# Seven rotating chunk loads in place of one whole-image load, and wider planned spacing of convolution and query, in a four-layer image network

**Trace summary.** How to read it: one execution, slowest core, us unless ns; L and a number is a source line. 1 busy time by engine, 2 the same in 40 slices (tenths; PEclk the granted TensorE clock), 3 DMA queues, 4 the chain that set the end, 5 groups by cost and what they waited for, 6 DMA issues and landing times.

```text
span 9658.6 us, 104005 instructions
## 1 busy us (share of the span) xinstructions
PE 6121.4 (63%) x33916; PEld 4229.4 (44%) x33916; DVE 6237.8 (65%) x14589; ACT 2677.2 (28%) x6234; POOL 6677.2 (69%) x7062
## 2 busy tenths in 40 slices
PE   4544355676667765676666765676666765576778
PEld 3333233454345533454345543454335543455356
DVE  6777665567756675667756776666766676566424
ACT  3333222322222222322222222322222222222122
POOL 5777777777777777777777777777777777776000
PEclk7666576887768876787778876788768877788889
DMA  4444325222432225222342225222252224321220
GB/s 151 131 132 137 94 72 192 61 61 74 136 116 60 61 74 189 64 60 75 97 156 59 61 74 176 76 60 58 74 194 60 60 74 145 107 60 55 74 83 7
DMA packets 582855, 905.72 MB, mean 94 GB/s; under 512 B 153489, under 2 KB 306961, under 8 KB 580253
## 3 DMA queue, kind: packets, MB, share of 16 engines
q0 software_dynamic: 225792, 462.87, 17.1%
q1 hardware_dynamic: 356520, 436.19, 13.7%
HBM read 788.36 MB, written 97.26 MB: 92 GB/s over the span
## 4 chain that ended last, share of the span: by engine, by line
POOL 46%; PE 19%; issue 16%; DVE 14%; ACT 4%; DMA 1%; SPq 0%; DVEq 0%; POOLq 0%; ACTq 0%
POOL got L584 46%; PE bank L736 6%; DVE samp L1315 5%; PE bank L725 3%; DVE got L1313 3%; PE bank L926 3%; PE bank L664 2%; DVE xt L1529 1%; PE bank L594 1%; DVE st L1338 1%; PE back_bank L654 1%; ACT wide L1139 1%; ACT L1010 1%; ACT hT L1007 0%; ACT L1003 0%
## 5 line engine op out<-in xcount | busy, mean ns | idle before, releaser
L584 POOL DMA_INDIRECT got<-patch_table,idx x7056 | 6674.8, 946 | 2235.2 <-issue 2144.8
L736 PE MATMUL bank<-rows,wide 128*112 128x129 f32 (+1 forms) x11200 | 1664.1, 296 | 516.6 <-ACT wide L1139 516.6
L736 PEld LDWEIGHTS bank<-rows,wide 128*112 128x112 f32 (+1 forms) x11200 | 1521.9, 194 | 850.5 <-ACT wide L1139 622.9
L1315 DVE TENSOR_REDUCE samp<-got 128x128 f32<-128x4608 f32 x196 | 1552.2, 7919 | 6.7
L1313 DVE TENSOR_TENSOR got<-got,front_bank 128x4608 f32<-128x4608 f32 x196 | 969.6, 4947 | 598.1 <-DMA got<-patch_table,idx 596.5
L725 PE MATMUL bank<-uq,flat 128*128 128x448 f16 (+1 forms) x2800 | 1067.0, 382 | 56.9 <-ACT uq L1027 56.0
L1139 ACT ACTIVATE wide<-bank 128x448 f32<-128x448 f32 (+1 forms) x1400 | 734.8, 540 | 1123.7 <-PE bank L725 1119.7
L1529 DVE SCALAR_TENSOR_TENSOR xt<-bank,share,xt 112x128 f32<-112x128 f32 x1792 | 626.9, 350 | 298.8 <-PE bank L926 246.8
L926 PE MATMUL bank<-c_r_w,u4T 128*112 128x512 f32 x896 | 530.2, 690 | 312.8 <-DVE xt L1529 225.7
L612 PE MATMUL front_bank<-c_w_om,featT 128*128 128x108 f32 x392 | 113.4, 384 | 675.3 <-issue 668.8
L725 PE MATMUL bank<-flat 128*128 128x448 f16 (+1 forms) x1400 | 534.3, 382 | 0.0
(11 more groups left out here) (233 smaller groups left out, 9317.5 us busy)
## 6 DMA issues: line engine op xcount, KB each, us to landing
ring<-in_e_w SPq DMA_DIRECT2D x1024, 256.0 KB
got<-patch_table,idx POOLq DMA_INDIRECT x7056
patch_table<-ring SPq DMA_DIRECT2D x224, 256.0 KB, 2.6
rows<-in_xT SPq DMA_DIRECT2D x8, 1822.0 KB, 9.5
features<-sel SPq DMA_DIRECT2D x8, 1568.0 KB, 5.8
featT<-features SPq DMA_DIRECT2D x196, 64.0 KB
xin<-in_x SPq DMA_DIRECT2D x196, 64.0 KB
x_dram<-x SPq DMA_DIRECT2D x196, 64.0 KB
```

Of the source, the lines that this page charges most:

```text
L584: pool.indirect_dma_start(got[:, t % 2, k], None, table, bass.IndirectOffsetOnAxis(ap=idx[:, t % 3, k:k + 1], axis=0))\
L736: mm = nc.tensor.matmul(bank[3 + a // 2][0:TT, (a % 2) * V1:(a % 2 + 1) * V1], E[0:k, g % 4, a * TT:(a + 1) * TT], val[0:k, t, :], start=( ...
L1315: V.tensor_reduce(samp[:].rearrange("p (g c) -> p g c", g=GROUPS), got[:, s].rearrange("p (g k) (q c) -> p g c (k q)", g=GROUPS, q=4), AX. ...
```

**Old kernel.**

- median of 3 runs: 9670.56 us (9664.21 to 9680.0)
- profiled execution, its own time: 9660.4 us
- its span: 9658.6 us
- TensorE matmul busy: 6121.4 us, 63%
- VectorE busy: 6237.8 us, 65%
- ScalarE busy: 2677.2 us, 28%
- GpSimd busy: 6677.2 us, 69%
- granted TensorE clock, mean: 0.769
- chain that ended last: POOL 46%, PE 19%, issue 16%, DVE 14%, ACT 4%

**Computes.**

```python
# layer 0: offsets and masks per token, 4 groups x 9 points, bilinear gather; two norms, one MLP
x = _L0_conv_ref(x, ...)
# layer 1: group norm over a whole image, 3x3 convolution, 1x1 product, residual
x = x + _L1_conv_ref(_gn(x), kernel, bias, W)
t = _to_tokens(x)
# layer 2: query scaled by a sum of key*value over all tokens; expert-choice FFN, 64 experts, top 8 tokens each
t = t + _L2_attn_ref(_ln_t(t), Wq, bq, Wk, bk, Wv, bv)
t = t + _L2_ffn_ref(_ln_t(t), gate_w, gate_b, weight1, weight2)
# layer 3: softmax attention of an image's 3136 tokens with themselves; 8 experts, top 2 per token
t = t + _L3_attn_ref(_ln_t(t))
t = t + _L3_ffn_ref(_ln_t(t), router_w, router_b, expert_w, expert_b)
```

**Change tried.**

`xt` grows from seven chunk places to eight, and the chunks of successive images take the places in turn. Each chunk is loaded by its own DMA as soon as the last tile that holds its tokens is stored and the chunk eight before has left its place; loads are serialised by `chunk_landed`, stores by `out_stored`. The turns of chunks 0 to 5 follow the end of the attention of the image before, which frees `rows` (`mix_copied`), and only the last chunk's turn follows the last tile. The first turned convolution chunk waits until the routing of the image before has read its last expert product. In the plan, the convolution starts 54 us after the last gather (69 before), its pieces are 13.5 us apart (10.5 before) and the query's 11.5 us (10.0 before); the attention of images 0 to 6 ends 4 us after the next image's last gather (29 us ahead of it before).

```diff
@@ -41,6 +41,7 @@
 ROUTED = 8
 KT = -(-HW // P)
 STEPS = CHUNKS * KT
+PLACES = CHUNKS + 1
 PQ = POS_TILES // 4
 SLOTS = 8
 QUADS, PERQ = 4, EXPERTS // 4
@@ -111,18 +112,23 @@
         return self.begin + self.tile * i
 
 
+def last_tile_of(n, j):
+    return ((n * HW + (j + 1) * CT) - 1) // P
+
+
 class Plan:
 
-
-    def __init__(self, n):
-        self.load = gathered_at(last_tile(n)) + 37
-        self.turn = self.load + 11
-        self.stat = self.turn + 14
-        self.conv = self.stat + 7
-        self.row = 10.5
+    def __init__(self, n, previous):
+        self.conv = gathered_at(last_tile(n)) + 54
+        self.stat = self.conv - 8
+        before = self.conv - 47 if n else 1130.0
+        self.load = [max(gathered_at(last_tile_of(n, j)) + 36.5,
+                         previous.route(j - 1) + 65 if previous and j else 1065.0) for j in range(CHUNKS)]
+        self.turn = [max(at + 7, before + 1.6 * j) for j, at in enumerate(self.load[:-1])] + [self.stat - 3]
+        self.row = 13.5
         self.kv = self.conv + 8 * self.row + 7
         self.query = self.kv + 3
-        self.ask = 10.0
+        self.ask = 11.5
         self.gate = self.query + 7 * self.ask + 8
         self.pool = self.gate + 24
         self.hidden = self.pool + 3
@@ -130,8 +136,8 @@
         self.outs = self.hidden + 64 * self.product + 4
         self.scatter = self.outs + 64 * self.product + 4
         self.attend = self.scatter + 71
-        later = gathered_at(last_tile(n + 1)) + 37 if n + 1 < N else self.attend + 570
-        self.chunk = (later - 66 - self.attend) / CHUNKS
+        end = gathered_at(last_tile(n + 1)) + 4 if n + 1 < N else self.attend + 504
+        self.chunk = (end - self.attend) / CHUNKS
         self.step = self.chunk / KT
 
     def route(self, j):
...
@@ -228,7 +234,16 @@
 
         fused = sb("fused", [P, 9, C])
         fused_bias = sb("fused_bias", [P, 1])
-        xt = sb("xt", [TT, IT, C])
+        xt = sb("xt", [TT, PLACES * CH, C])
+
+        def place(n, j):
+            return (n * CHUNKS + j) % PLACES * CH
+
+        def chunk_of(n, j):
+            return xt[:, place(n, j):place(n, j) + CH, :]
+
+        def block_of(n, j, a):
+            return xt[:, place(n, j) + a, :]
         flat = sb("flat", [P, CHUNKS * CT])
         uT = flat[:].rearrange("p (j t) -> p j t", j=CHUNKS)
...
@@ -527,18 +543,10 @@
 
                 def rest():
                     yield 1080.0
-                    sp.dma_start(kernelT[:, 0:9 * C], io["kernelT"]).then_inc(img_landed.sem, 16)
+                    sp.dma_start(kernelT[:, 0:9 * C], io["kernelT"]).then_inc(kernel_landed, 16)
                     for n in range(N):
-                        at = Plan(n)
-                        yield at.load
-                        for s in range(2):
-                            sp.wait_ge(x2_stored[s], 16 * ((last_tile(n) - s) // 2 + 1))
-                        if n:
-                            out_stored.wait(sp, n - 1, 16 * CHUNKS)
-                        else:
-                            sp.wait_ge(staged, 2 * N * POS_TILES)
-                        sp.dma_start(xt[:], image_view(x2_dram, n)).then_inc(img_landed.sem, 16)
-                        yield at.load + 20
+                        at = PLANS[n]
+                        yield at.conv - 10 if n else 1165.0
                         if n == 0:
                             sp.wait_ge(projected, N * POS_TILES)
                             for s in range(4):
@@ -554,18 +562,36 @@
                             for a, row, tile, key, count in key_parts(j):
                                 sp.dma_start(val[key:key + count, tile, 0:C], un[row:row + count, j % 2, a, :])\
                                     .then_inc(val_landed[j % 2].sem, 16)
+
+                def stores():
+                    for n in range(N):
                         for j in range(CHUNKS):
-                            yield at.route(j) + 62
+                            yield PLANS[n].route(j) + 62
                             expert_read.wait(sp, n, (j + 1) * CH * 2)
-                            sp.dma_start(chunk_view(out_dram, n, j), xt[:, j * CH:(j + 1) * CH, :])\
-                                .then_inc(out_stored.sem, 16)
-                weave(feeds(), fronts(), tiles(), rest())
+                            if n + j:
+                                sp.wait_ge(out_stored, 16 * (n * CHUNKS + j))
+                            sp.dma_start(chunk_view(out_dram, n, j), chunk_of(n, j)).then_inc(out_stored, 16)
+                def chunks():
+                    for n in range(N):
+                        for j in range(CHUNKS):
+                            yield PLANS[n].load[j]
+                            if n == j == 0:
+                                sp.wait_ge(staged, 2 * N * POS_TILES)
+                            for s in range(2):
+                                sp.wait_ge(x2_stored[s], 16 * ((last_tile_of(n, j) - s) // 2 + 1))
+                            g = n * CHUNKS + j
+                            if g >= PLACES:
+                                sp.wait_ge(out_stored, 16 * (g - PLACES + 1))
+                            if g:
+                                sp.wait_ge(chunk_landed, 16 * g)
+                            sp.dma_start(chunk_of(n, j), chunk_view(x2_dram, n, j)).then_inc(chunk_landed, 16)
+                weave(feeds(), fronts(), tiles(), rest(), chunks(), stores())
                 sp.wait_ge(feat_stored, 16 * N)
                 for s in range(4):
                     sp.wait_ge(patch_stored[s], 16 * N * PQ)
                 for s in range(2):
                     sp.wait_ge(x2_stored[s], 16 * (TILES // 2))
-                out_stored.wait(sp, N - 1, 16 * CHUNKS)
+                sp.wait_ge(out_stored, 16 * N * CHUNKS)
 
...
                     for n in range(N):
-                        at = Plan(n)
+                        at = PLANS[n]
                         for j in range(CHUNKS):
-                            yield at.turn + 1.8 * j
-                            if j == 0:
-                                img_landed.wait(pe, n + 1, 16)
+                            yield at.turn[j]
+                            if n == j == 0:
                                 pe.wait_ge(fuse_copied, 4)
+                            g = n * CHUNKS + j
+                            pe.wait_ge(chunk_landed, 16 * (g + 1))
                             if j >= 2:
                                 gimg_copied.wait(pe, n, j - 1)
-                            turn(lambda a: cols(j % 2, a), lambda a: xt[:, j * CH + a, :], TT).then_inc(turned.sem, 1)
+                            turn(lambda a: cols(j % 2, a), lambda a: block_of(n, j, a), TT).then_inc(turned.sem, 1)
                         yield at.stat + 1
                         mean_ready.wait(pe, n, 1)
-                        nc.tensor.matmul(bank[2][:, 0:1], cst["group_avg"][:], cmv[:, 0:1], start=True, stop=True)\
+                        nc.tensor.matmul(bank[3][:, 0:1], cst["group_avg"][:], cmv[:, 0:1], start=True, stop=True)\
                             .then_inc(gmean_ready.sem, 1)
                         yield at.stat + 3
                         spread_ready.wait(pe, n, 1)
@@ -775,6 +802,8 @@
                                 conv(n, j)
                             if 1 <= j <= CHUNKS:
                                 yield now + 0.1
+                                if j == 1 and n:
+                                    expert_read.wait(pe, n - 1, 2 * CH * CHUNKS)
                                 turn_c(n, j - 1)
                             if j >= 2:
                                 yield now + 0.2
...
-                        at = Plan(n)
-                        yield at.load + 1
-                        if n == 0:
+                        at = PLANS[n]
+                        yield at.turn[0] - 0.5
+                        if n:
+                            mix_copied.wait(dve, n - 1, CHUNKS)
+                        else:
                             dve.wait_ge(staged, 2 * N * POS_TILES)
                             dve.wait_ge(feat_stored, 16 * N)
                         for k, strip in enumerate((grows[:, 0, :], grows[:, H + 1, :], grows[:, 1:1 + H, 0],
                                                    grows[:, 1:1 + H, W + 1])):
                             V.memset(strip, 0.0).then_inc(border_zeroed.sem, 1)
                         for j in range(CHUNKS):
-                            yield at.turn + 1.8 * j + 1.4
+                            yield at.turn[j] + 1.4
                             gimg_copied.wait(dve, n, j + 1)
                             V.bn_stats(cstat[:, j], grows[:, 1 + j * CROWS:1 + (j + 1) * CROWS, 1:1 + W])\
                                 .then_inc(stats_taken.sem, 1)
...
@@ -1376,7 +1407,7 @@
                         V.bn_aggr(cmv[:], cstat[:].rearrange("p j k -> p (j k)")).then_inc(mean_ready.sem, 1)
                         yield at.stat + 2
                         gmean_ready.wait(dve, n, 1)
```

(36 more changed lines are left out.)

**After the run.** The edit hardly moved the run time (-0.43%).

The changed kernel took 9627.58 us (9626.35 to 9632.62, six runs) beside 9671.97 us (9664.21 to 9680.0, six runs) of the kernel before: ratio 0.9957, 95% interval [0.9947, 0.9967], 44.4 us by the medians. The two profiled executions are nearer to each other, 9660.4 and 9632.62 us: the one of before lies just under its other runs, the one of after is the slowest of its six.

A forecast was written before the change was run, and what follows sets the result against it. GpSimd's gathers were taken to set the time, leaving the path behind the last gather; 27.5 us there and some 6 us of waits gave 33.5 us off 9670.56, likeliest 9637 us, range 9612 to 9673.

The forecast's parts named there:

- The last tile: After the last gather: last tile's weighting need not queue behind image 6's routing; 15 of 25 us counted as gain.
- Load and turns: Between last store and convolution: one chunk loaded instead of seven, 7.5 us; six of seven turns done earlier, 5 us.
- The tail's sum: Path from last gather to last image's convolution: 7.5 + 5 + 15 = 27.5 us off.
- the tail behind the convolution: From the first conv on: same order as before, so nothing won or lost there.
- GpSimd's waits: While gathers run: GpSimd's waits for VectorE's sums, 20.1 us, shrink by some 6 us.
- The feared loss: Borders and chunk turns queued behind a mix 10 us late at seven images: gathers wait, about 9,710 us; slower 0.12.

**Why the prediction came out right in the sum, and where its terms were off.**

The forecast was 9637 us, 33.5 us faster, by four terms: the last tile no longer queues behind the routing of the image before (15), only one chunk is loaded behind the last store (7.5), six of seven turns are done early (5), and GpSimd waits less (6). Measured were 9627.58 us, 44.4 us faster.

- **The main cause** is the order of the work around the gathers, in two parts. In the tail, 29.7 us were gained between the last gather's start and the end (746.6 to 716.9 us), because the last tile's weighting no longer stands behind the preceding image's routing on VectorE, and the tokens of the next convolution are there by chunks. And the wide spacing of the convolution's pieces keeps that from being lost at the gathers: with the convolution's spacing alone put back to 10.5 us the tail stayed short (719.7 us), but GpSimd waited 55.1 us for VectorE's sums, the last gather came 38.6 us later after the first, and the whole gain was gone, 9668.12 us, ratio to before 1.0001 [0.9992, 1.001]. The profiled pair shows the tail's part alone; 16.6 of the 44.4 us lie in executions without a profile.
- **The last tile, forecast 15 us**: the step was right and too small. Its weighting started 30.1 us after the last gather's start before and 4.0 us after the change, its store 22.2 us earlier by the same count. The forecast took 15 of 25 us, for data that it put 5 us behind the last gather's start, which none of its rows shows; where VectorE waited for nothing else, with the convolution's spacing put back, the weighting started 2.6 us behind it (8949.75 to 8952.32). That the changed kernel needs the later planned end of the attention for this is shown by putting that end back alone: the weighting lay 36.5 us behind again, and the tail was 745.2 us with all the early loads in place. It is not the only way: in the kernel before, with the wide spacing alone and the attention's end as it was, the weighting lay 17.7 us behind and 15.1 us of the tail were gained. How much of the 22.2 us belongs to which, the runs do not separate.
- **Load and turns, forecast 12.5 us**: they are worth nearly that by themselves, but the path gave back most of it. With the attention's planned end put back, and the routing with it out of the way, store to convolution took 11.1 us, 11.8 less than the 22.9 before. With all loads and turns put behind the last tile it took 30.6 us, 12.3 more than the 18.3 in the change. But 18.3 is only 4.6 us less than before, since the routing of the preceding image, now planned later, runs in that stretch: expert products hold TensorE until 8972.86 while the first normed rows were being made from 8966.29 on. The forecast counted the early turns and the shorter load in full, and not that the moved routing would stand in the same place.
- **The tail's sum**: 22.2 + 4.6 = 26.8 us where the forecast had 15 + 12.5 = 27.5. That these agree is luck: one term was 7.2 us too small, the other 7.9 us too large. To the measured 29.7 us belong 1.5 us more because the first two convolution pieces took 15.06 us where they had taken 16.55, which the forecast put at nothing; the other 1.4 us lie behind. In the first 5 us of these pieces TensorE's granted clock was 0.50 before (the 1.2 GHz level; TensorE had waited 14.65 us for the load and then turned blocks with pauses) and 0.72 in the mean after, where expert products ran until the convolution began; it was 1.00 later in both. That the tail behind the convolution runs as before held: from the third piece to the end 643.8 us before (9014.77 to 9658.6), 642.4 us after (8988.36 to 9630.8).
- **GpSimd's waits, forecast 6 us of 20.1**: all but 2.1 us of them went, and 14.1 us could be won at most, since 0.30 us of each wait lie between any two gathers. What that was worth the profiled pair does not show, since the gathers themselves took 15.1 us longer in the profiled execution of after and the last started no earlier. In the kernel with only the query's spacing put back the waits were as small (2.4 us), the gathers as quick as before (946 ns), and the last one came 13.8 us earlier than before (8825.0 against 8838.8 us after the first); it took 9616.67 us. So the waits can be worth that much. The 14.7 us by which the measured 44.4 exceed the tail's 29.7 would fit, but no trace shows them in the changed kernel itself, and the spread of the runs before (9664.21 to 9680.0 us) is as large.
- **The feared loss, 9,710 us by late borders and turns that make the gathers wait for sums**, has the right kind and nearly the right price, but did not happen, and what brings such a loss in these runs is another thing, the plan's spacing and its order. In this very kernel with both spacings put back GpSimd waited 132.4 us and the time was 9735.9 us; with the attention's end put back 77.4 us and 9721.81 us. In the tail, where no gathers run, a convolution piece came every 9.98 us (8988.36 to 8998.34); beside the gathers of this kernel every 13.6 us, whichever of the two spacings was planned. A plan of 10.5 us puts a tile's weighting in VectorE's queue behind six pieces instead of four, and its sum fell behind: it started 45.8 us after the tile's last gather against 31.0 us for the same tile. Late borders and turns as a trigger were not tested by themselves.
- The parts do not add. The wide spacing alone, in the kernel before, took 9644.12 us, 24 of the 44; rotating chunks with both narrow spacings took 9735.9 us, more than the kernel before. Why both narrow spacings together cost 132.4 us of waits, when the convolution's alone cost 55.1 and the query's 2.4, stays open.

**What to carry to other kernels.**

Where an engine works without pause, price a change by two numbers kept apart: when its last piece starts, and how long the path behind that piece is; here changes moved one without the other. A planned order has to leave room for what is woven into it: compare the planned distance of two pieces with the one they keep beside that other work (13.6 us here, against 9.98 alone), and look how far the buffered consumer falls behind before the producer stands. A wait that moves off the path helps only as far as nothing else was moved into the same stretch.

**What the runs showed of the hardware.**

The same 7,056 gathers took 946 ns in the mean in five of the eight profiled kernels, 947 with the convolution's spacing back, and 948 in the change and in the kernel before with wide spacing, 15.1 and 12.4 us over all of them. Both of these hardly waited, but the kernel with the query's spacing back hardly waited either and had 946, so the runs do not bear out that few waits make longer gathers; the cause is open.

A gather's record ends before its data are there. In the kernel with the convolution's spacing back the last gather starts at 8949.7 us and its record is over 0.95 us later, and VectorE, idle for 5.60 us, waits until 8952.32:

```profile
8952.32 4.95 DVE L1342 TENSOR_TENSOR got<-got,front_bank 128x4608 f32<-128x4608 f32 x1 [5.60 <-DMA got<-patch_table,idx]
```

The Trainium skill (Perfetto Trace Analysis, section "DMA Instruction — SWDGE (GPSIMD)") states that such a record ends when the last descriptor is written and not when the data have moved; by that rule the weighting must come later than the record's end, and the trace agrees, with 1.7 us.
